# Paired maxima tiles, reordered score steps with filler products, and scale loads in two halves

### What is the reference?

```python
# x (8, 256, 512), mask (8, 512); C = 256, T = 512, 16 heads of 16, F = 4096
Q, K, V = (einsum('oc,bct->bto', W, x) per head for W in (Wq, Wk, Wv))
att = einsum('bhqd,bhkd->bhqk', Q, K) / sqrt(16) + b[0]
att = softmax(att * m + (1 - m) * -1e30)
y = einsum('bhqk,bhkd->bhqd', att, V)            # (B, C, T) after the transpose
# feed-forward on y.reshape(tokens, 512); weights are 4-bit codes times a scale per block of 32
Wg, Wu, Wd = (dequant_nvfp4(packed, scales) for gate, up, down)
out = x + (gelu(y @ Wg.T) * (y @ Wu.T)) @ Wd.T
```

### What was edited?

The first 16 maximum tiles are issued in pairs, with the two projection pieces or fillers behind both. In the loop over duos each step issues a maximum tile ahead of each half of the scores, the value products are distributed over the steps by two tables (`between`, `behind`), and a filler stands in every step of duo 0 and in every later step that has no product between its halves. The transpose of the next maxima moves ahead of the second maximum tile. ScalarE makes the high row of the maxima ahead of the first exponential of a duo and sends both rows behind it, one step earlier. The last duo's order of products changes. Each load of scales becomes two of 384 KB with a semaphore each; for pairs 0 and 1 the halves stand one behind another duo's maxima. GpSimd waits once for the values' projection before its first weights.

```diff
--- before.py
+++ after.py
@@ -187,7 +187,8 @@
         scale_step = sem("scale_step")
         scale_out = sem("scale_out")
         packed_in = [sem("packed_in0"), sem("packed_in1")]
-        scales_in = [sem("scales_in0"), sem("scales_in1")]
+        scales_hi_in = [sem("scales_hi_in0"), sem("scales_hi_in1")]
+        scales_lo_in = [sem("scales_lo_in0"), sem("scales_lo_in1")]
         dq_step = sem("dq_step")
         code_s = sem("code_s")
         w_vector = sem("w_vector")
@@ -213,6 +214,10 @@
             if value > 0:
                 eng.wait_ge(signal, value)
 
+        def half_in(n, a):
+
+            return (scales_hi_in, scales_lo_in)[a][n % 2]
+
         def wait_apart(eng, spare, signal, value):
 
             eng.wait_ge(signal, value)
@@ -275,12 +280,13 @@
                 wait_from(sp, dq_step, DQ_STEPS * (n - 1))
                 sp.dma_start(nibbles[:, n % 2, 1], packed[n]).then_inc(packed_in[n % 2], 16)
 
-            def load_scales(n):
+            def load_scales(n, halves=(0, 1)):
 
                 wait_from(sp, w_vector, vector_count(n - 2))
                 wait_from(sp, w_pool, min(n - 1, POOL_PAIRS))
-                sp.dma_start(scale_in[:, n % 2], scale_dram[n].unsqueeze(0).broadcast_to(
-                    [P // SCALE_ROWS, SCALE_ROWS, 2, COLS])).then_inc(scales_in[n % 2], 16)
+                for a in halves:
+                    sp.dma_start(scale_in[:, n % 2, a], scale_dram[n, :, a].unsqueeze(0).broadcast_to(
+                        [P // SCALE_ROWS, SCALE_ROWS, COLS])).then_inc(half_in(n, a), 16)
 
             def maxima_landed(d):
 
@@ -314,16 +320,17 @@
             fill(sp, 0, 1, 1, all_slots, stack_in[1])
 
             sp.wait_ge(scale_out, 16)
-            maxima_landed(2)
-            load_scales(0)
-            maxima_landed(3)
-            load_scales(1)
+            load_scales(0, (0,))
             maxima_landed(4)
+            load_scales(0, (1,))
+            maxima_landed(5)
+            load_scales(1, (0,))
+            maxima_landed(6)
+            load_scales(1, (1,))
             load_packed(2)
+            maxima_landed(7)
             load_packed(3)
-            maxima_landed(5)
             load_scales(2)
-            maxima_landed(6)
             load_scales(3)
             load_packed(4)
             load_packed(5)
@@ -380,8 +387,8 @@
 
             def weights(n, a):
 
+                pool.wait_ge(half_in(n, a), 16 * (n // 2) + 16)
                 if a == 0:
-                    pool.wait_ge(scales_in[n % 2], 16 * (n // 2) + 16)
                     wait_apart(pool, pool_spare, code_s, n + 1)
                 else:
                     wait_apart(pool, pool_spare, w_pool_hi, n + 1)
@@ -396,6 +403,7 @@
                 wait_apart(pool, pool_spare, y_hi_s, g + 1)
                 nc.gpsimd.tensor_tensor(quad_of(y_lo, g), f, quad_of(y_hi, g), ALU.subtract).then_inc(y_lo_s, 1)
 
+            pool.wait_ge(v_proj, 2)
             weights(0, 0)
             weights(0, 1)
             split_y(0)
@@ -501,10 +509,10 @@
                 for k in range(TT):
                     if k == AV_STEP and d % 2 == 0 and d > 0:
                         copy_av(d // 2 - 1)
+                    if k == 0 and d + 1 < DUOS:
+                        max_high(d + 1)
                     exponentials(d, k)
                     if k == 0 and d + 1 < DUOS:
-                        max_high(d + 1)
-                    if k == 1 and d + 1 < DUOS:
                         move_maxima(d + 1)
             copy_av(QUADS - 1)
 
@@ -578,7 +586,8 @@
 
             def weights(n):
 
-                dve.wait_ge(scales_in[n % 2], 16 * (n // 2) + 16)
+                for a in range(2):
+                    dve.wait_ge(half_in(n, a), 16 * (n // 2) + 16)
                 wait_from(dve, down_mm, n - RING + 1)
                 dve.wait_ge(code_s, n + 1)
                 for a in range(2):
@@ -786,8 +795,15 @@
                     last.then_inc(av_done, 1)
 
 
-            pv_halves = {(0, 0): [(-1, 1, 1), (-1, 2, 0)], (0, 1): [(-1, 2, 1)], (0, 2): [(-1, 3, 0), (-1, 3, 1)],
-                         (1, 1): [(0, 0, 0)], (1, 2): [(0, 0, 1)], (1, 3): [(0, 1, 0)]}
+            between = {(0, 0): (-1, 2, 0), (0, 1): (-1, 2, 1), (0, 2): (-1, 3, 0), (1, 2): (0, 0, 1), (1, 3): (0, 1, 0)}
+            behind = {(0, 2): (-1, 3, 1), (1, 1): (0, 0, 0), (1, 3): (0, 1, 1)}
+
+            def product_part(table, d, k):
+
+                if (d % 2, k) in table:
+                    quad, step, half = table[(d % 2, k)]
+                    if d // 2 + quad >= 0:
+                        product_v(d // 2 + quad, step, half)
 
             def transpose_y(g):
                 pe.wait_ge(av_out, g + 1)
@@ -815,42 +831,39 @@
             for n in range(KEEP):
                 last = nc.tensor.matmul(psum[0:1, 4, :], one, one.broadcast_to([P, T]), start=True, stop=True)
             last.then_inc(warm_mm, 1)
-            for n in range(TILES + AHEAD):
-                max_tile(n)
-                if n == TILES:
+            for m in range((TILES + AHEAD) // 2):
+                max_tile(2 * m)
+                max_tile(2 * m + 1)
+                if m == 0:
+                    pe.wait_ge(proj_lo_s, 3)
+                if m == TILES // 2:
                     transpose_maxima(0)
-                if 2 * TT <= n < 3 * TT or n == TILES + AHEAD - 1:
-                    nc.tensor.matmul(psum[0:1, 0, :], one, one.broadcast_to([P, T]), start=True, stop=True)
-                at = n % TT
-                if n == 0:
-                    pe.wait_ge(proj_lo_s, 3)
-                if n < TT:
-                    project_part(3, at % CK, at // CK)
-                elif n < 2 * TT:
-                    project_part(4, at % CK, at // CK)
-                elif n >= 3 * TT:
-                    if at == 0:
-                        pe.wait_ge(any_set, 2)
-                    project_v(1, at)
+                    pe.wait_ge(any_set, 2)
+                for n in (2 * m, 2 * m + 1):
+                    at = n % TT
+                    if n < TT:
+                        project_part(3, at % CK, at // CK)
+                    elif n < 2 * TT:
+                        project_part(4, at % CK, at // CK)
+                    elif n < 3 * TT:
+                        nc.tensor.matmul(psum[0:1, 6, :], one, one.broadcast_to([P, T]), start=True, stop=True)
+                    else:
+                        project_v(1, at)
             for d in range(DUOS - 1):
                 for k in range(TT):
                     tiles = step_tiles(d, k)
-                    halves = [(d // 2 + quad, step, half) for quad, step, half in pv_halves.get((d % 2, k), [])
-                              if d // 2 + quad >= 0]
-                    score_half(d, k, 1)
                     for n in tiles[0:1]:
                         max_tile(n)
-                    for at in halves[0:1]:
-                        product_v(*at)
-                    if d < 2 and not halves:
+                    score_half(d, k, 1)
+                    product_part(between, d, k)
+                    if d == 0 or (d % 2, k) not in between:
                         nc.tensor.matmul(psum[0:1, 2 * (k % 2), :], one, one.broadcast_to([P, T]), start=True, stop=True)
-                    score_half(d, k, 0)
+                    if k == 0:
+                        transpose_maxima(d + 1)
                     for n in tiles[1:2]:
                         max_tile(n)
-                    if k == 0:
-                        transpose_maxima(d + 1)
-                    for at in halves[1:2]:
-                        product_v(*at)
+                    score_half(d, k, 0)
+                    product_part(behind, d, k)
                     if k == Y_STEP and d % 2 == 1 and d > 1:
                         transpose_y(d // 2 - 1)
 
@@ -895,17 +908,17 @@
             gate_or_up(0, 0, first_rows, (0,))
             scores(d, 1)
             gate_or_up(0, 0, first_rows, (1,))
+            scores(d, 2)
             product_v(g, 0, 0)
             product_v(g, 0, 1)
-            scores(d, 2)
-            transpose_y(g - 1)
+            scores(d, 3)
             product_v(g, 1, 0)
             product_v(g, 1, 1)
-            scores(d, 3)
-            gate_or_up(0, 1, first_rows, (0,))
+            transpose_y(g - 1)
             for k in (2, 3):
                 product_v(g, k, 0)
                 product_v(g, k, 1)
+            gate_or_up(0, 1, first_rows, (0,))
             gate_or_up(0, 1, first_rows, (1,))
             gate_or_up(1, 0, first_rows, (0,))
             transpose_y(g)
```

### Where does the old version spend its time?

How to read it: one execution, slowest core, us unless ns; L and a number is a source line. 1 busy time by engine, 2 the same in 40 slices (tenths; PEclk the granted TensorE clock), 3 DMA queues, 4 the chain that set the end, 5 groups by cost and what they waited for, 6 DMA issues and landing times.

```text
span 209.9 us, 4049 instructions; the slowest of 8 cores (208.5 to 209.9 us)
## 1 busy us (share of the span) xinstructions
PE 200.8 (96%) x1694; PEld 131.2 (63%) x1694; DVE 161.1 (77%) x213; ACT 110.9 (53%) x111; POOL 45.6 (22%) x31
## 2 busy tenths in 40 slices
PE   8999898898999999999999999999999999999993
PEld 2454242222323256988878878878878878878872
DVE  6799958888989695869889878878878878755122
ACT  3776717777776883476634742742742742711210
POOL 6530099107999922000000000000000000000000
PEclk9999959999999999999999999999999999999999
DMA  5737030364415045071854773573573563300002
GB/s 133 203 92 227 27 124 1 152 149 119 113 23 132 1 112 118 1 166 25 190 125 81 172 176 84 119 171 82 125 182 81 116 150 73 80 0 3 0 0 102
DMA packets 8262, 21.14 MB, mean 101 GB/s; under 512 B 1347, under 2 KB 5251, under 8 KB 8244
## 3 DMA queue, kind: packets, MB, share of 16 engines
q1 hardware_dynamic: 7488, 19.73, 38.8%
q0 software_dynamic: 432, 0.99, 1.4%
q10 hardware_dynamic: 324, 0.17, 0.3%
HBM read 17.96 MB, written 1.32 MB: 92 GB/s over the span
## 4 chain that ended last, share of the span: by engine, by line
PE 85%; DVE 5%; ACT 5%; issue 3%; ACTq 0%
PE psum L868 13%; PE psum L869 13%; PE psum L870 13%; PE psum L782 7%; PE psum L883 7%; PE psum L884 7%; PE psum L882 7%; PE psum L760 5%; PE psum L736 4%; ACT p_exp L462 3%; PE psum L717 2%; DVE maxima L596 2%; PE psum L709 2%; PE psum L811 1%; PE psum L701 1%
## 5 line engine op out<-in xcount | busy, mean ns | idle before, releaser
L868 PE MATMUL psum<-y_hi,w_ring 128*128 128x256 f16 (+1 forms) x288 | 72.1, 261 | 0.0
L870 PE MATMUL psum<-y_hi,w_ring 128*128 128x256 f16 (+1 forms) x288 | 72.0, 261 | 0.0
L869 PE MATMUL psum<-y_lo,w_ring 128*128 128x256 f16 (+1 forms) x288 | 72.0, 261 | 0.0
L585 DVE TENSOR_TENSOR w_ring<-code,scale_in 128x3072 f16<-128x3072 f16 x28 | 47.9, 1751 | 0.0
L596 DVE TENSOR_REDUCE maxima<-psum 128x1 f32<-128x512 f32 x64 | 41.6, 683 | 4.9 <-PE psum L736 4.2
L462 ACT ACTIVATE p_exp<-psum,any_scale 128x1024 f32<-128x1024 f32 x32 | 35.3, 1118 | 12.4 <-PE psum L760 12.1
L440 ACT CAST code<-code 128x3072 f16<-128x3072 fp8e4 x15 | 41.2, 2747 | 0.0
L523 ACT CAST in_hi<-inter 128x512 f16<-128x512 f32 x16 | 9.9, 618 | 42.9 <-DVE inter L666 42.9
L868 PEld LDWEIGHTS psum<-y_hi,w_ring 128*128 128x128 f16 x288 | 28.2, 98 | 3.6 <-issue 1.1
L869 PEld LDWEIGHTS psum<-y_lo,w_ring 128*128 128x128 f16 x288 | 28.2, 98 | 2.6
L870 PEld LDWEIGHTS psum<-y_hi,w_ring 128*128 128x128 f16 x288 | 28.2, 98 | 2.5
(11 more groups left out here) (83 smaller groups left out, 167.3 us busy)
## 6 DMA issues: line engine op xcount, KB each, us to landing
scale_in<-scale_halves SPq DMA_DIRECT2D x16, 768.0 KB, 6.2
nibbles<-packed SPq DMA_DIRECT2D x16, 192.0 KB, 4.6
w_ring<-scales SPq DMA_DIRECT2D x1, 768.0 KB, 5.7
scale_halves<-w_ring POOLq DMA_DIRECT2D x1, 768.0 KB, 4.5
x_in<-x SPq DMA_DIRECT2D x2, 256.0 KB, 4.4
w_proj<-w_qkv SPq DMA_DIRECT2D x1, 384.0 KB, 6.2
k_stack<-qk_parts SPq DMA_DIRECT2D x3, 128.0 KB, 2.1
q_stack<-qk_parts SPq DMA_DIRECT2D x3, 128.0 KB, 2.1
```

The lines of the kernel that those rows point to most:

```text
L585: nc.vector.tensor_tensor(w_ring[:, n % RING, a], code_16[:, n % 2], scale_in[:, n % 2, a].unsqueeze(1).broadcast_to([P, 2, COLS]), ALU.mu ...
L868: nc.tensor.matmul(dst, w_hi, y_hi[:, k, rows], start=(k == 0), stop=False)
L869: nc.tensor.matmul(dst, w_hi, y_lo[:, k, rows], start=False, stop=False)
L870: last = nc.tensor.matmul(dst, w_lo, y_hi[:, k, rows], start=False, stop=(k == TT - 1))
```

### How long did it take before?

| | before |
|---|---|
| median of 3 runs | 212.53 us |
| the profiled execution: its own time | 211.72 us |
| its span, slowest core (cores 208.5 to 209.9) | 209.9 us |
| TensorE busy | 200.8 us (96%) |
| VectorE busy | 161.1 us (77%) |
| ScalarE busy | 110.9 us (53%) |
| GpSimd busy | 45.6 us (22%) |
| granted TensorE clock, 26 to 32 us, core 6 | 0.50 of full speed |
| the same, 34 to 200 us, core 6 | 1.00 |

### What was expected?

Attention, up to about 76 us, was taken to set the end, with TensorE gapless behind it. 2.3 + 0.5 - 1.3 = 1.5 us less, taken as 1.2, gave 211.3 us, 8 times in 10 within 209.9 to 213.2.

### Faster or slower?

The edit saved 1.5% of the run time.

The changed kernel takes 210.01 us (median of 13 runs, 208.82 to 212.56) against 212.86 us before in the same comparison; the ratio is 0.9853, 95% interval 0.9833 to 0.9873, that is 3.1 us less. The ratio leaves out the runs in a slower state of the chip, so it isn't the quotient of the two medians. The prediction had 211.3 us with a range that holds the median, but a gain of 1.2 us: the sign was right, the size was less than half of what came.

The account below looks back on a forecast made before the run.

Parts of the forecast that it names:

- VectorE waits 4.0 us for ScalarE's row of maxima: Attention loop: about 2.3 of VectorE's 4.0 us waits lie there; taking the row ahead of the exponential removes nearly all.
- The split loads only delay GpSimd's weights by 0.8 us: GpSimd's second weight operation starts about 0.8 us later; VectorE's decode ends as much later, within 2.6 us to spare.
- the danger that the prediction saw: Held halves land 3 us later, VectorE's spare is used up, TensorE waits at the feed-forward start: 213.5 us; slower 0.18.
- Eight more fillers cost 1.3 us: Attention loop: eight more filler products take 2.5 us of TensorE time, roughly half in idle time, costing perhaps 1.3 us.
- a risk of the pairs: Profiled core: the lower clock of 26 to 32 us could also fall elsewhere with the paired opening tiles.
- The paired opening is worth 0.5 us: Opening tiles: with pairs the reductions, 0.69 us each, set the pace instead of 0.75 us; about 0.5 us over eight tiles.
- A gain in the attention reaches the end: Behind the attention, up to about 76 us, TensorE runs without a gap, so a microsecond won there should reach the end.
- The ruler used for it: On three cores the kernel's end follows the last small maxima operation (L600) by 139.4 to 139.5 us.

### Why was the prediction right in sign and wrong in size?

The kernel became 3.1 us faster (ratio 0.9853, 0.9833 to 0.9873), where 1.2 us were forecast. The sum was 2.3 us for VectorE's waits, 0.5 for the pairs, less 1.3 for the fillers. The step that failed most is the last: the eight fillers were charged as a loss of 1.3 us, and they cost the loop 0.23 us and keep the clock up. Two terms were put at nothing: TensorE's waits for the landing of the maxima's rows, and a shorter end of the kernel, 0.7 to 0.9 us of the 3.1.

The main cause, shown by runs: three parts of the change give the whole gain. These are ScalarE sending the maxima's rows earlier, the large loads of scales halved and kept away from these rows, and a few filler products. The first two shorten TensorE's and VectorE's waits, and the fillers keep TensorE's clock up through the idle moments that are left. With TensorE's old order of work and five fillers they give 0.9843 (0.9805 to 0.9882), as much as the whole change. The loads alone gave 0.9960, ScalarE's order alone 1.0067, both together 0.9955. Loads and fillers with ScalarE's old order, and ScalarE's order and fillers with the old loads, weren't run with TensorE's old order.

TensorE's new order adds nothing to the time that can be measured, though it shortens the attention's loop over the duos of heads by 0.6 us (36.28 in place of 36.87). What takes this back isn't shown; the likely reason is the clock before the loop. In the profiled run three cores of the changed kernel show it halved there, and they are its three slowest (207.0 to 208.2 us, the others 205.5 to 206.2). With single opening tiles and five fillers no core shows it.

- **VectorE waits 4.0 us for ScalarE's row of maxima, 2.3 us of it in the loop, and taking the row first removes nearly all.** The wait did go, and in the changed kernel this part can't be missed: with ScalarE's order put back it took 1.0039 of the time before, in a loop longer than the old one (40.6 us). Its own size was smaller than the term: on top of the new loads it shortened the loop from about 38.2 to 36.75 us on cores whose clock held, 1.45 us, and part of that is the next point. Made alone it was 1.4 us slower (1.0067).
- **What the prediction left out: the landing of the maxima's rows, a DMA of 2 KB.** It read the waits of the slowest core only, where this one was 0.8 us. On the other cores of the kernel before TensorE's weight loads waited 1.5 to 3.7 us for it. The landing took 3.0 to 3.5 us there, and 4.5 to 5.5 us on the cores that waited for it in kernels where a 768 KB load of scales started just ahead of it. The Trainium skill, "DMA: Bandwidth & Descriptors", section "Queues, rings and completion order", says that the queues of SP and ACT are rings on the same 16 DMA engines, which take packets from them in turn; the trace agrees with a small transfer on the one being slowed by a large one on the other (5.48 us with the load issued 0.1 us ahead of the rows).
- **The split loads only delay GpSimd's weights by 0.8 us.** This is where the prediction had the wrong role. In the changed kernel they did delay GpSimd on the slowest core, by 1.7 us, and 0.9 of the 2.6 us of spare time was left, so that nothing was lost; on core 1 GpSimd ended at 73.5 us in place of 73.6. With the split loads alone the spare time was used up, and up to 0.9 us was lost by it: the danger that the prediction saw is real, and the earlier rows of the whole change avoid it. But with whole loads in their old places the changed kernel took 1.0009: the loads were worth 3.3 us of the 212.5, partly by the rows' landing and the clock that falls after such a wait (three cores), partly by a shorter end.
- **Eight more fillers cost 1.3 us.** This step failed most plainly, in its sign. Half of their 2.5 us was taken to fall into idle time. In the loop they cost 0.23 us (36.28 against 36.05), so over nine tenths did; in the changed kernel TensorE waits 4.2 us in all for VectorE's reductions. And they earn: with the old order of work the ratio is 0.9843 with five of them and 0.9955 without, 2.4 us, because the granted clock no longer falls to 0.50 in the loop. One fall costs 1.4 us (a period of 7.85 us for 6.45), and since the metric is the slowest of eight cores, one core is enough. The prediction spoke of the clock only as a risk of the pairs. The Trainium skill, "TensorE: Matmul & The Clock Gate", section "What's actually happening", says that the lower rate is the default and activity lifts it; the trace agrees as far as one fall came behind a stretch in which TensorE was busy 0.34 of 2 us. But two cores with the same busy times, 1.89 and then 1.09 of 2 us, differed: one fell to 0.50, one kept 1.00.
- **The paired opening is worth 0.5 us.** No gain shows: the first low row comes 6.3 us after the first reduction, before and after. TensorE now runs two projection pieces behind each pair, and VectorE, which ran without a break, idles about 0.4 us after every fourth tile. The low clock that the prediction feared with the pairs did come more often ahead of the loop: on 17 of 40 cores in five profiled runs with pairs, on 6 of 40 in five without. The pairs weren't run alone.
- **A gain in the attention reaches the end.** This held. On a core whose clock stayed at its full level before and after (core 1) the loop is 2.28 us shorter, and the last VectorE operation ends 2.26 us earlier. But the core's span is 3.0 us shorter: 0.74 us came behind that operation, and no term of the prediction stood for it. The ruler used for it, 139.4 us from the last low row to the end (139.1 to 139.8 over all eight cores), came out at 139.1, but by two changes that cancel in part: the row is now made ahead of an exponential, and so 0.55 us earlier relative to the rest, and the end behind the last VectorE operation is 0.9 us shorter in the median.

Open: why the end is shorter with halved loads, how the 3.3 us of the loads divide between the halving and the later places (neither was run apart), and whether the pairs bring the early falls of the clock.

### What carries over to other kernels?

When a kernel on all cores is as slow as its slowest core, read the waits of every core before a change is priced: the profiled core can be the one without the wait that matters. Undoing one part at a time can make each part look like the whole gain (here 4.0 us for ScalarE's order, 3.3 for the loads and 2.2 for TensorE's program, of 3.1), so run the parts alone and in steps as well. A filler product in front of an idle moment can be nearly free and still be worth over a microsecond, if the clock falls in that moment without it. And look at the whole span: of the 3.0 us that core 1 gained, 0.74 lay behind the last computation.

### What did the runs show of the hardware that was not expected?

- On seven cores a wait of 1.4 to 2.5 us for the 2 KB DMA was followed by 3 to 7 us at a granted clock of 0.50, the level of 1.2 GHz in place of 2.4. On two cores of the kernel with ScalarE's order alone a wait of 1.5 and 1.6 us was not, so a fall isn't certain. Nor does it need such a wait: in the kernel with the new loads, ScalarE's new order and TensorE's old program it fell on core 4 behind a stretch with TensorE busy 1.09 of 2 us and no idle time longer than 0.91 us. Five fillers more took the falls in the loop from five of eight cores to none, in one profiled execution of each.
- From the end of the last VectorE operation to the end of the span it takes 2.15 to 2.49 us on all cores of the eight profiled kernels with halved loads, and 2.69 to 4.01 us on all cores of the three with whole loads, though on core 1 the last of these loads is issued at about 174 us, over 30 us ahead of the end, and its like land in about 6. On core 1 of the kernel before and of the changed kernel the last operation is

```profile
205.13 0.42 DVE L687 SCALAR_TENSOR_TENSOR x_in<-psum,x_in 128x256 f32<-128x256 f32 x1 [0.23 <-PE psum L884]
```

```profile
202.87 0.42 DVE L696 SCALAR_TENSOR_TENSOR x_in<-psum,x_in 128x256 f32<-128x256 f32 x1 [0.23 <-PE psum L897]
```

  in spans of 208.5 and 205.5 us. The page counts 8262 DMA packets before and 10566 after for the same 21.14 MB. What of this makes the end longer stays open.
- VectorE's decode took until GpSimd's multiplication had ended, whichever of its three operations met it: 4.44 us for the shift before (it ends at 75.17 us, GpSimd's operation at 74.96), 6.65 us for the combination of two tiles after (77.45 and 76.64), 6.27 us for the middle one on core 4 with the split loads alone (78.03 and 77.61), against 0.35, 0.96 and 0.56 us undisturbed.
